# f32 and split products shared out over the tiles of a gate, block 1 scaled on VectorE, one product for the row coefficients, and the bracket product in another bank

### What is the reference?

```python
def reference(x, cond, itok, Wv, bv, Wo, bo, Wg1, bg1, Wg2, bg2, gamma, beta):
    mask = (cond < 0.8)                      # per batch and feature
    # where a batch has an all-zero mask, feature itok of it is set to 1
    x = x + mask[:, None, :] * x             # x is (8, 512, 256): a gain of 1 or 2
    v = cond @ Wv.T + bv
    attn = v @ Wo.T + bo                     # one row per batch
    attn_b = broadcast(attn[:, None, :])
    h1 = gelu(concat([x, attn_b], -1) @ Wg1.T + bg1)
    g = sigmoid(h1 @ Wg2.T + bg2)            # one gate per token
    fused = g * attn_b + (1 - g) * x
    mean, var = fused.mean(-1), fused.var(-1)
    return x + (fused - mean) * rsqrt(var + 1e-5) * gamma + beta
```

### Which lines change?

- Block 0 of batches 1 to 7 is multiplied in f32 for tiles 0 and 1 and in high and low parts for tiles 2 and 3 only; the high and low parts are made for those two tiles alone.
- ScalarE makes the whole block 0 ahead of tile 1 and the high part behind it. Block 1 is scaled on VectorE, which does that and the low part ahead of combines 0 and 1.
- GpSimd writes the row coefficients of every batch with one product into columns of their own; before, only the last batch had this form. It scales batch s in stage s, behind the factors of batch s - 1, and in one piece instead of two.
- The bracket product writes bank 1 instead of a bank of the turn-back. The row turn of stage 1 now waits for the bracket rows, the turn-back for the x gains alone.

```diff
@@ -32,7 +32,8 @@
 X_SLOTS = 3
-XG_PIECES = 2
+XG_PIECES = 1
+SPLIT = 2 * P
 HALF = BATCH // 2
@@ -53,8 +54,8 @@
 K_IDENT, K_LANE = 0, P
-K_NEGLO, K_ONEHOT = K_LANE + BATCH, K_LANE + BATCH + 1
-K_PERM = K_ONEHOT + BATCH * BATCH
+K_NEGLO = K_LANE + BATCH
+K_PERM = K_NEGLO + 1
 K_TILE = K_PERM + P
@@ -65,7 +66,6 @@
     k[:, K_IDENT:K_IDENT + P] = np.eye(P)
-    k[:, K_ONEHOT:K_PERM] = np.eye(BATCH).reshape(1, -1)
     for half in (0, LO):
@@ -143,8 +143,8 @@
         xT = sb("xT", [P, SLOTS, KB, TOKENS])
-        xT_hi = sb("xT_hi", [P, SLOTS, TOKENS], f32r)
-        xT_lo = sb("xT_lo", [P, SLOTS, TOKENS], f32r)
+        xT_hi = sb("xT_hi", [P, SLOTS, TOKENS - SPLIT], f32r)
+        xT_lo = sb("xT_lo", [P, SLOTS, TOKENS - SPLIT], f32r)
         xg = sb("xg", [P, BATCH, TILES, D])
@@ -166,19 +166,17 @@
         pt = sb("pt", [P, SLOTS, TILES])
-        qt = sb("qt", [P, TILES])
         xp = sb("xp", [P, TILES // 2, D])
-        lhs = sb("lhs", [P, SLOTS + 1, P])
+        lhs = sb("lhs", [P, BATCH * P])
         lhs_hi = sb("lhs_hi", [P, P], f32r)
         lhsT = sb("lhsT", [P, P], f32r)
-        lhs_mu = [lhs[:, u, Q_ROWS:MU_ROWS].rearrange("p (i c) -> p i c", i=TILES) for u in range(SLOTS + 1)]
 
...
         lhs_bank = bank[1][:, 0:P]
-        gain_bank = [e_bank[2], e_bank[3]]
+        gain_bank, bracket_bank = [e_bank[2], e_bank[3]], bank[1][:, 0:D]
 
@@ -192,9 +190,14 @@
 
-        def lhs_slot(b, u):
-
-            return SLOTS if b == BATCH - 1 else u
+        def lhs_cols(b):
+
+            return lhs[:, b * P:(b + 1) * P]
+
+        def lhs_written(b):
+
+            at, apart = b * (P + TILES * PARTS), Q_ROWS - b * TILES * PARTS
+            return lhs[:, at:at + 2 * apart].rearrange("p (w r) -> p w r", w=2)[:, :, 0:TILES * PARTS].rearrange("p w (i c) -> p w i c", i=TILES)
 
@@ -202,7 +205,7 @@
         stored = sem("stored")
-        cleared = sem("cleared")
+        cleared, lhs_cleared = sem("cleared"), sem("lhs_cleared")
         table_loaded = sem("table_loaded")
@@ -337,10 +340,10 @@
             pool.memset(minus_half[:], -0.5).then_inc(cleared, 1)
-            pool.memset(lhs[:], 0.0).then_inc(cleared, 1)
-            pool.wait_ge(cleared, 10)
-            for u in range(SLOTS + 1):
-                pool.memset(lhs[:, u, MU_ROWS:L_ROWS], 1.0).then_inc(cleared, 1)
+            pool.memset(lhs[:], 0.0).then_inc(lhs_cleared, 1)
+            pool.wait_ge(lhs_cleared, 1)
+            for b in range(BATCH):
+                pool.memset(lhs_cols(b)[:, MU_ROWS:L_ROWS], 1.0).then_inc(lhs_cleared, 1)
 
@@ -354,56 +357,39 @@
                 pool.wait_ge(tanh_done, b + 1)
+                if b:
+                    pool.wait_ge(lhs_ready, b)
+                    pool.wait_ge(pt_ready, b)
                 pool.tensor_scalar(tm[:], th[:, u], -1.0, None, ALU.add).then_inc(pool_step, 1)
...
                 base = b * POOL_STEPS
-                if b == LAST:
-                    pool.wait_ge(pool_step, base + 2)
-                    pool.tensor_tensor(tq[:, 1], tm[:], stat[:, u, :, mean_at(b)], ALU.mult).then_inc(pool_step, 1)
+                pool.wait_ge(pool_step, base + 2)
+                pool.tensor_tensor(tq[:, 1], tm[:], stat[:, u, :, mean_at(b)], ALU.mult).then_inc(pool_step, 1)
                 pool.wait_ge(ve_ready, b + 1)
                 pool.tensor_tensor(rs[:], ve[:, u], minus_half[:], ALU.pow).then_inc(pool_step, 1)
-                pool.wait_ge(pool_step, base + 3 + (b == LAST))
+                pool.wait_ge(pool_step, base + POOL_STEPS)
+                pool.tensor_tensor(lhs_written(b), tq[:].unsqueeze(3).to_broadcast([P, 2, TILES, PARTS]),
+                                   rs[:].unsqueeze(1).unsqueeze(3).to_broadcast([P, 2, TILES, PARTS]), ALU.mult).then_inc(lhs_ready, 1)
                 if b >= SLOTS:
                     pool.wait_ge(out_ready, (b - SLOTS + 1) * TILES)
-                    pool.wait_ge(lhs_psum, b - SLOTS + 1)
-                if b == LAST:
-                    at = slice(LAST * TILES * PARTS, MU_ROWS)
-                    pool.tensor_tensor(
-                        lhs[:, SLOTS, at].rearrange("p (w i c) -> p w i c", w=2, i=TILES), tq[:].unsqueeze(3).to_broadcast([P, 2, TILES, PARTS]),
-                        rs[:].unsqueeze(1).unsqueeze(3).to_broadcast([P, 2, TILES, PARTS]), ALU.mult).then_inc(lhs_ready, 2)
-                    pool.tensor_tensor(pt[:, u], tm[:], rs[:], ALU.mult).then_inc(pt_ready, 1)
-                    return
                 pool.tensor_tensor(pt[:, u], tm[:], rs[:], ALU.mult).then_inc(pt_ready, 1)
-                pool.tensor_tensor(qt[:], tp, rs[:], ALU.mult).then_inc(pool_step, 1)
-                pool.wait_ge(pt_ready, b + 1)
-                pool.tensor_tensor(
-                    lhs_mu[u][:, :, 0:3], pt[:, u].unsqueeze(2).to_broadcast([P, TILES, 3]),
-                    stat[:, u, :, mean_at(b)].unsqueeze(2).to_broadcast([P, TILES, 3]), ALU.mult).then_inc(lhs_ready, 1)
-                pool.wait_ge(pool_step, base + POOL_STEPS)
-                onehot = consts_sb[:, b * BATCH + K_ONEHOT:(b + 1) * BATCH + K_ONEHOT]
-                pool.tensor_tensor(
-                    lhs[:, u, 0:Q_ROWS].rearrange("p (b i c) -> p b i c", b=BATCH, i=TILES),
-                    qt[:].unsqueeze(1).unsqueeze(3).to_broadcast([P, BATCH, TILES, PARTS]),
-                    onehot.unsqueeze(2).unsqueeze(3).to_broadcast([P, BATCH, TILES, PARTS]), ALU.mult).then_inc(lhs_ready, 1)
-
-            pool.wait_ge(s_consts, 16)
-            pool.wait_ge(xg_gain_ready, 1)
-            scaled_x(0)
+
+            pool.wait_ge(lhs_cleared, 1 + BATCH)
 
...
                     factors(s - 1, o)
-                if has(s, -1):
-                    if s + 1 < HALF:
-                        pool.wait_ge(xg_gain_ready, (s + 1) // 2 + 1)
-                    elif s + 1 == HALF:
+                if s < BATCH:
+                    if s < HALF:
+                        pool.wait_ge(xg_gain_ready, s // 2 + 1)
+                    elif s == HALF:
                         pool.wait_ge(late_gains_loaded, 16)
-                    scaled_x(s + 1)
+                    scaled_x(s)
 
@@ -431,11 +417,7 @@
                 act.wait_ge(xt_loaded[x_slot(b)], nth_load(b))
-                scaled(b, 0, xT_hi[:, o]).then_inc(xT_hi_ready, 1)
-
-            def whole_k1(b, o):
-
-                scaled(b, 1, xT[:, o, 1]).then_inc(k1_ready, 1)
+                nc.scalar.activation(xT_hi[:, o], xt_sb[:, x_slot(b), 0, SPLIT:TOKENS], ACT.Copy, scale=gain[:, 0, b:b + 1]).then_inc(xT_hi_ready, 1)
 
@@ -457,7 +439,7 @@
                     if i == 0 and has(s, 2):
-                        act.wait_ge(lhs_ready, (s - 1) * 2)
+                        act.wait_ge(lhs_ready, s - 1)
 
@@ -500,11 +482,10 @@
                         nc.scalar.activation(gain_rows[:], e_bank[3][:, 0:D], ACT.Copy).then_inc(gain_rows_ready, 1)
+                    whole_k0(s + 1, o)
+                    tile(1)
                     high_k0(s + 1, o)
-                    tile(1)
-                    whole_k0(s + 1, o)
                     tile(2)
-                    whole_k1(s + 1, o)
                     square(0, s, u)
@@ -554,7 +535,7 @@
 
-            dve.wait_ge(cleared, 12)
+            dve.wait_ge(cleared, 9)
             dve.wait_ge(v_ready, 1)
@@ -620,8 +601,16 @@
                     dve.wait_ge(xT_hi_ready, b)
-                    nc.vector.scalar_tensor_tensor(xT_lo[:, o], xt_sb[:, x_slot(b), 0], gain[:, 0, b:b + 1], xT_hi[:, o].bitcast(f32),
+                    nc.vector.scalar_tensor_tensor(xT_lo[:, o], xt_sb[:, x_slot(b), 0, SPLIT:TOKENS], gain[:, 0, b:b + 1], xT_hi[:, o].bitcast(f32),
                                                    ALU.mult, ALU.subtract).then_inc(xT_lo_ready, 1)
+
+                def whole_k1():
+
+                    b = s + 1
+                    dve.wait_ge(xt_loaded[x_slot(b)], nth_load(b))
+                    if b >= SLOTS:
+                        dve.wait_ge(e_ready, (b - 1) * PAIR)
+                    nc.vector.tensor_scalar(xT[:, o, 1], xt_sb[:, x_slot(b), 1], gain[:, 1, b:b + 1], None, ALU.mult).then_inc(k1_ready, 1)
 
@@ -636,7 +625,7 @@
                     dve.wait_ge(ln_rhs_psum, 1)
-                    nc.vector.tensor_scalar(ln_rhs[:, i], e_bank[2][:, 0:D], consts_sb[:, K_TILE + i:K_TILE + i + 1], None, ALU.mult).then_inc(ln_rhs_ready, 1)
+                    nc.vector.tensor_scalar(ln_rhs[:, i], bracket_bank, consts_sb[:, K_TILE + i:K_TILE + i + 1], None, ALU.mult).then_inc(ln_rhs_ready, 1)
 
@@ -694,7 +683,6 @@
                     if s == 1:
-                        bracket_rows(0)
                         bracket_rows(1)
@@ -702,14 +690,16 @@
                         x_gains(0)
+                    if s < LAST:
+                        whole_k1()
+                        low_part()
                     if done:
...
                         combine(1)
-                    if s < LAST:
-                        low_part()
+                    if s == 1:
```

(26 more changed lines are left out.)

### What does the profiler show before the change?

One profiled execution on the slowest core, in us unless ns is written; L12 is line 12 of the kernel. 1 busy time (PEld: TensorE's weight loads), 2 busy tenths in 40 slices (PEclk: granted clock), 3 DMA queues, 4 the chain that ended last, 5 costly groups with the idle time before them and its releaser, 6 DMA issues.

```text
span 68.6 us, 1448 instructions
## 1 busy us (share of the span) xinstructions
PE 59.0 (86%) x399; PEld 51.4 (75%) x399; DVE 48.8 (71%) x199; ACT 49.6 (72%) x176; POOL 42.5 (62%) x88
## 2 busy tenths in 40 slices
PE   4998999999407999999999999999999999967800
PEld 4977689999207999889889888988888877855700
DVE  0065469969993058978988996997899798479510
ACT  0735927999931579999899899899989936931230
POOL 6500000599899505997999699799799965056000
PEclk9999999999996589999999999999999999999999
DMA  0999689799989810019939975992500700702634
GB/s 0 252 292 359 206 335 413 241 323 404 363 232 370 332 72 0 0 74 349 356 139 303 320 287 222 304 392 86 241 0 5 306 0 5 296 14 87 224 125 180
DMA packets 5072, 14.59 MB, mean 213 GB/s; under 512 B 692, under 2 KB 1224, under 8 KB 5064
## 3 DMA queue, kind: packets, MB, share of 16 engines
q1 hardware_dynamic: 4744, 14.20, 57.2%
q10 hardware_dynamic: 320, 0.30, 1.3%
HBM read 10.30 MB, written 4.20 MB: 211 GB/s over the span
## 4 chain that ended last, share of the span: by engine, by line
POOL 43%; PE 14%; ACT 13%; issue 12%; DMA 8%; SPq 2%; DVE 2%; POOLq 1%; DVEq 0%; ACTq 0%
POOL xg L351 18%; POOL rs L367 11%; DMA wg_a<-in_wga 8%; POOL pt L379 5%; PE bank L847 5%; ACT junk_a L470 4%; ACT bank L464 3%; POOL lhs L387 3%; PE bank L873 3%; ACT xT L422 2%; POOL tm L357 2%; POOL tq L358 2%; PE bank L785 2%; PE bank L896 2%; POOL qt L380 1%
## 5 line engine op out<-in xcount | busy, mean ns | idle before, releaser
L351 POOL TENSOR_TENSOR xg<-x_sb,xg_gain 128x512 f32<-128x512 f32 x16 | 20.5, 1301 | 10.0 <-DVE xg_gain L629 10.0
L847 PE MATMUL bank<-wg_x,xT 128*128 128x260 f32 (+2 forms) x72 | 21.7, 392 | 0.0
L616 DVE CUSTOM_DVE_ANT_0 junk_v<-bank,wg_sb 128x256 f32<-128x256 f32 x32 | 13.4, 419 | 6.0 <-ACT bank L464 5.9
L470 ACT ACTIVATE junk_a<-bank,stat 128x256 f32<-128x256 f32 x32 | 15.1, 477 | 3.0 <-PE bank L873 3.0
L873 PE MATMUL bank<-consts_sb,xT 128*128 128x128 f32 x64 | 10.8, 295 | 3.6 <-issue 3.2
L847 PE MATMUL bank<-wg_hi,xT_hi 128*128 128x260 f32 (+2 forms) x28 | 13.6, 484 | 0.0
L649 DVE SCALAR_TENSOR_TENSOR xg<-xg,pt,bank 128x256 f32<-128x256 f32 x30 | 12.9, 475 | 0.6 <-PE bank L889 0.6
L464 ACT ACTIVATE bank<-bank 128x256 f32<-128x256 f32 x32 | 12.5, 390 | 0.0
L847 PEld LDWEIGHTS bank<-wg_x,xT 128*128 128x128 f32 x72 | 11.7, 197 | 0.6 <-DVE z L616 0.3
L873 PEld LDWEIGHTS bank<-consts_sb,xT 128*128 128x128 f32 x64 | 7.5, 148 | 5.8 <-issue 4.4
L422 ACT ACTIVATE xT<-xt_sb,gain 128x512 f32<-128x512 f32 x16 | 11.3, 711 | 0.1
(11 more groups left out here) (103 smaller groups left out, 95.9 us busy)
## 6 DMA issues: line engine op xcount, KB each, us to landing
xt_sb<-in_xt SPq DMA_DIRECT2D x8, 512.0 KB, 5.5
x_sb<-in_x SPq DMA_DIRECT2D x8, 512.0 KB, 6.2
out<-xg SPq DMA_DIRECT2D x6, 512.0 KB, 3.3
out<-xg SPq DMA_DIRECT2D x3, 256.0 KB, 2.0
xg_gain<-late_gain_rows SPq DMA_DIRECT2D x1, 512.0 KB, 7.0
wv_sb<-in_wv SPq DMA_DIRECT2D x1, 256.0 KB, 2.9
wo_sb<-in_wo SPq DMA_DIRECT2D x1, 256.0 KB, 3.3
wg_a<-in_wga SPq DMA_DIRECT2D x1, 256.0 KB, 5.2
```

The lines of the kernel that those rows point to most:

```text
L351: pool.tensor_tensor(xg[:, b, at], x_sb[:, x_slot(b), at], xg_gain[:, b:b + 1].to_broadcast([P, step_of, D]), ALU.mult).then_inc(xg_ready, 1)
L470: nc.scalar.activation(junk_a[:, u, i], e_pair(b, u, i // 2)[:, (i % 2) * D:(i % 2 + 1) * D], ACT.Square, bias=stat[:, u, i, mean_at(b):me ...
L616: nc.vector.tensor_tensor_reduce(junk_v[:, i], h_bank[h_at(s * TILES + i)][:, W_AT:W_END], wg2_sb[:], 1.0, 0.0, ALU.mult, ALU.add, accum_o ...
L847: mm(h_bank[h_at(s * TILES + i)][:, cols], x1, w, start=(n == 0), stop=False)
```

### How fast was the old version?

| | |
|---|---|
| time, median of 3 runs | 70.63 us (70.63 to 71.06) |
| time of the profiled execution | 70.44 us |
| its span | 68.6 us |
| PE / PEld busy | 59.0 us (86%) / 51.4 us (75%) |
| DVE busy | 48.8 us (71%) |
| ACT busy | 49.6 us (72%) |
| POOL busy | 42.5 us (62%) |
| chain of waits, largest shares | POOL 43%, PE 14%, ACT 13%, issue 12%, DMA 8% |
| PE busy from 20 to 26 us / from 38 to 44 us | 4.99 / 5.92 us, granted clock 0.72 / 1.00 |

### Faster or slower?

Change in run time: +4.5%.

The kernel after took 74.14 us, median of 4 runs (73.69 to 74.20); before 70.84 us. The ratio is 1.045 with an interval of 1.039 to 1.051: slower, at 74.14 us against the 74.4 us that were forecast.

The account below looks back on a forecast made before the run. The prediction took stage 1's wait for bracket rows and the steady stage's turn-back 0, waiting for combines 0 and 1, to decide: 70.63 - 3.5 + 7.4 = 74.5 us; it predicted 74.4 us, range 71.8 to 76.6.

Parts of the forecast that it names:

- two of its terms: Gain of 3.5 us in stage 1 and loss of about 7.4 us in stages 2 to 6.
- mechanism and sign: Stages 2 to 6: low part, waiting for high part, delays combines 0 and 1, thus turn-back 0; slower over 1%: 0.83.
- The steady stage: Stages 2 to 6: each grows from 5.74 us to 7.2 us, as TensorE loses 1.5 us in each.
- The wait ahead of the turn-back: Turn-back 0, stages 2 to 6: comes at 46.7 where TensorE is ready at 45.2, 1.5 us lost.
- TensorE's own work between two waits: Steady stage: 5.7 us of TensorE's own work, to which the 1.5 us wait adds for 7.2 us.
- the loss from the first gate of stage 2 to turn-back 0 of stage 6: Stages 2 to 6: 1.5 us lost in each, about 7.4 us in all.
- The f32 products: Gate 1 of the steady stage: an f32 tile costs TensorE about 0.1 us more than three split products.
- The early gain: Stage 1: turn-back no longer waits for bracket rows; stage 2's first gate at about 20.8 against 24.3 us, 3.5 us gained.
- the row turn of stage 1: Stage 1: takes over the wait for the bracket rows; expected at about 20.0 us with VectorE's order of after.
- the slow clock behind the wait in stage 1: Stage 1: slow clock after TensorE's wait goes away too; included in the 3.5 us gain, no size of its own.
- The strongest way to the other side: Steady stage: GpSimd holds it near 5.7 us, hiding the combines' delay; 67.5 us; faster by over 1% had chance 0.12.

### Why was the prediction right, and where two of its terms were off?

**The main cause.** The kernel was forecast at 74.4 us and took 74.14 us, beside 70.84 us before. It is slower since turn-back 0 of the stages 2 to 6 (TensorE writes x back into a PSUM bank) needs the bank that combines 0 and 1 free (VectorE's last passes over the batch two stages earlier). The change put VectorE's low part (block 0 less its high part) ahead of these combines, and the low part waits for the high part, which ScalarE now makes only behind tile 1. Turn-backs stood 5.75 us apart before and 6.85 us after, with TensorE idle for about 1.35 us ahead of each by the profile's modelled ends (1.50 us counted from starts). With the low part alone put back behind the combines, everything else of the change kept, they stood 5.79 us apart and the kernel took 68.55 us instead of 74.14 us. This was the forecast, mechanism and sign.

**The steady stage was forecast too long.** The forecast was 7.2 us; 6.85 us was measured. The wait ahead of the turn-back was sized right: 1.5 us forecast, and 1.50 us measured from starts. The step that was off is TensorE's own work between two waits, taken as 5.7 us, nearly the whole old stage, although the prediction itself gave TensorE about 0.3 us of slack there. It is 6.84 - 1.50 = 5.34 us. The old stage of 5.75 us held about 0.55 us of small waits: 0.18 us ahead of turn-back 0; 0.2 us ahead of turn-back 1, which started 0.32 us behind the row turn (TensorE's transpose of the row coefficients) where 0.12 us is enough, as it needs combines 2 and 3 and these stood behind the low part; and 0.17 us in the starts of two gates, which now follow turn-back 1 and the bracket product by 0.43 and 0.47 us instead of 0.50 and 0.57. The f32 products took some 0.1 us of it back. Once the stage has one long wait, the small ones vanish in it. So the loss from the first gate of stage 2 to turn-back 0 of stage 6 was 5.8 us, not 7.4: 1.4 us in stage 2 ((28.02 - 23.13) - (28.03 - 24.52)) and 4.4 us in the four stages after it ((55.41 - 28.02) - (50.98 - 28.03)).

**The f32 products cost little, as forecast.** An f32 tile was taken as 0.1 us longer than a split one; gate 1 took 0.99 us from its first product to that of gate 2 in the kernel after (45.13 to 46.12) and 0.90 us before (43.23 to 44.13). With the f32 products and block 1 on VectorE kept and the low part back behind the combines, the stage is 5.79 us, within 0.05 us of before. So they are not what made the kernel slower.

**The early gain was forecast too large.** 3.5 us were expected to be won by the start of stage 2; its first gate came 1.4 us earlier, at 23.13 against 24.52 us. (The forecast set this start at 24.3 us in the kernel before, where only the gate's weight load began.) Of the rest, 0.7 us is no part of the change as far as the traces tell: a weight transfer landed at 8.48 instead of 7.80 us in this execution, and the first gates behind it started as much later; the kernel before with the low part moved, whose start is the same program, had turn-back 0 of stage 0 at 13.79 us as well, against 13.06. The step that failed is the row turn of stage 1, expected at about 20.0 us: it came at 22.56, and TensorE had stood 1.15 us for the last bracket rows, which VectorE writes. One reason is that VectorE's low part was taken at its usual length. In stage 0 it took 2.59 us instead of 0.48, because GpSimd's product of scaled x, now one piece of 2.47 us, had started 0.17 us ahead of it. With GpSimd's work in two pieces the low part took 1.50 us, and the stretch from turn-back 0 of stage 0 to turn-back 1 of stage 1 became 1.09 us shorter, the same amount. But TensorE still stood 1.16 us ahead of the row turn in that run. The other reason is VectorE's order in stage 1: block 1 and the low part, from 20.09 to 21.28 us, stand ahead of the last two bracket rows. What that costs alone no run shows. The Trainium skill, page SBUF — State Buffer, section Who interferes with whom, has the rule: a VectorE instruction with two SBUF inputs contends with a GpSimd instruction that reads SBUF. It calls the shared port pair an exclusive lock. By that rule the low part, which reads x and the high part from SBUF, waits for the piece that runs, and the traces agree: 2.59 us behind a piece of 2.47, 1.50 us behind one of about 1.4. The combines, with one input in PSUM, kept their 0.43 us each beside GpSimd's pieces.

**A gain behind the last wait was not in the sum.** From turn-back 0 of stage 6 to the end the kernel before took 17.6 us (68.6 - 50.98) and the kernel after 17.0 us (72.4 - 55.41). Half of the difference, 0.34 us, lies ahead of stage 7's turn-back 0 (5.95 us before, 5.61 after), where turn-back 1 of stage 6 starts 0.11 us behind the row turn instead of 0.31. The other half lies behind it; in the trace of before, the row turn of stage 7 stood for GpSimd's coefficients:

```profile
57.18 0.35 POOL L387 TENSOR_TENSOR lhs<-qt,consts_sb 128x96 f32<-128x96 f32 x1
...
57.58 0.33 PE L881 MATMUL bank<-consts_sb,lhs 128*128 128x128 f32 x1
```

GpSimd's last product for the coefficients (with the one-hot columns) ended at 57.53 and the row turn followed at 57.58, 0.65 us behind the start of turn-back 0. After, the coefficients are one product and the row turn started 0.44 us behind it (61.46 - 61.02), which is TensorE's own pace. That is 0.2 us.

**The sum.** Measured on the spans: -1.4 + 5.8 - 0.6 = +3.8 us (68.6 to 72.4). Forecast: -3.5 + 7.4 = +3.9 us. The total came out because a gain 2.1 us too large and a loss 1.6 us too large nearly cancelled, with the 0.6 us of the end making up the difference. That the total fits to 0.3 us is luck. The mechanism was right, the sizes of both terms were not.

Most of the early gain is the slow clock behind the wait in stage 1. From turn-back 0 of stage 0 to the first gate of stage 2 took 11.46 us before (24.52 - 13.06) and 9.38 us after (23.13 - 13.75), but 9.89 us (23.68 - 13.79) in a run of the kernel before with the low part moved ahead of the combines, which has the same stages 0 and 1 and in which the clock stayed up. So of the 2.1 us between the first two numbers 1.6 us is the clock and 0.5 us the order of work. The kernel before shows the slow clock only in part of its runs: those with a mean granted clock of 1.00 took about 69.7 us, and beside them the kernel after is 4.4 us slower.

**The strongest way to the other side did not come.** It said that the steady stage is held by GpSimd and that the combines' delay would be hidden there, with 67.5 us. With only the low part moved ahead of the combines in the kernel before, the kernel took 71.87 us beside 70.74 us; the wait ahead of turn-back 0 grew by 0.65 us and the stage by 0.31 us. So half of a small delay was hidden. Where TensorE got it back is in the trace: combines 2 and 3 came earlier by the low part that no longer stood ahead of them, and turn-back 1 lost its wait. Whether GpSimd held the old stage stays open. Its instructions make up the profile's chain of waits there, and the move shortened one of them, a small product of row factors (pt), from 0.65 to 0.20 us; but it had its coefficients 0.2 us ahead of the row turn, and stood 0.46 us in the stage for VectorE's variance. After the change this no longer matters: GpSimd stands 1.6 us in each of the stages 3 to 6 for ScalarE's tanh, and a delay of more than 1 us, as in the change, was not hidden.

### What carries over to other kernels?

When a pass is moved to another place in an engine's order, follow not only its own duration but also what it waits for: here the low part of 0.48 us brought with it a wait of 0.62 us for ScalarE, in front of the combines that free a bank for an engine that had waited only 0.18 us for them before. Put work whose result is needed only in the next stage behind the work that frees a buffer in this one. When such a forecast fits, check each term in the trace of after: a sum that fits may hold two errors.

### What did the runs show of the hardware that was not expected?

- A VectorE pass with two SBUF inputs that started just behind a long GpSimd product waited it out: 2.59 us instead of 0.48 us. It also goes the other way: in the kernel before, GpSimd's product pt of 128x4 elements, started at 45.16 within VectorE's low part (45.00 to 45.75), ended at 45.81 after 0.65 us; with the low part moved ahead it took 0.20 us.
- The granted clock fell in some runs of the kernel before and not in others. These are the stretches from 20 to 26 us (busy time of PE, PEld, DVE, ACT and POOL, then granted clock, DMA share and GB/s) of the kernel before and of the kernel before with the low part moved, both behind an idle time of TensorE of 3.2 us:

```profile
20.00:26.00 6.00, 4.99 (x26) 4.77 (x27) 2.20 (x11) 2.90 (x14) 3.65 (x8) 0.72 0.64 242
```

```profile
20.00:26.00 6.00, 4.25 (x31) 4.09 (x32) 3.75 (x18) 3.71 (x16) 4.38 (x10) 1.00 0.70 274
```

In the first TensorE resumed at the lower level, 1.2 GHz (turn-back 0 took 0.92 us); in the second at 2.4 GHz (0.63 us). The kernel before took about 69.7 us in the five runs with a mean clock of 1.00 and about 70.9 us in the eight with 0.975, so the fall cost some 1.2 us; with the low part moved, three of four runs had 0.971 to 0.973. The kernel after has no such long idle time, and its four runs have mean clocks of 0.99 to 1.00; the same holds for the three other kernels built from it. The Trainium skill, page TensorE: Matmul & The Clock Gate, section What's actually happening, has a clock set by how busy TensorE has been, as judged in a window that is "free-running" and doesn't restart with the kernel. By that rule the same idle time can bring the clock down in one run and not in another, and these runs agree: five of thirteen kept it.
